# Three places for the x blocks, x1 of group 1 turned later, and the last moments taken sooner, in a GNN, LSTM and attention kernel

## The chip, the cores and the metric

The kernel runs on one core of a Trainium2 chip. The metric is the time of one execution on the device in microseconds (us), the median of several runs. TensorE is called PE in the profile, VectorE DVE, ScalarE ACT, GpSimd POOL and SyncE SP.

## The reference, cut to what matters

The input x is 64 graphs of 128 nodes with 128 features, float32. Two layer-normed residual blocks follow each other.

```python
h = relu(einsum('ts,bsh->bth', adj, x @ Wg0 + bg0))
h = relu(einsum('ts,bsh->bth', adj, h @ Wg1 + bg1))
for p in range(1, 5):                        # windows of 1, 2, 3 and 4 nodes
    wins = h[:, :nw * p, :].reshape(Bv * nw, p, Hd)
    last = lstm_last(Wih[p-1], Whh[p-1], bih[p-1], bhh[p-1], wins)
    h = h.at[:, idx, :].set(last)            # the last node of each window
x = layernorm(x + h)                         # called x1 below
qkv = x @ W                                  # 4 heads of 32
out = softmax(q @ k.T / sqrt(32) + mask) @ v # mask: -inf where adj == 0
x = layernorm(x + out)
```

## The kernel before

The 64 graphs are worked in 16 groups of four (NG = 16, GB = 4), as tiles of 128 x 512. Each engine has its own program, written out by hand, and runs it strictly in order; semaphores tie the programs together. `seen(n)` is a threshold on a counter. There are three stages.

**Graph stage.** PE goes through turns g = 0, 1, 2, ... In turn g it makes AX of group g (`per_graph(AX, x_tile...)`, eight matmul records at L1030, with adj_t), H0 of group g-1 (L1172), U of group g-2 (L1030, out of w1), H1 of group g-3 (L1030) and the first LSTM step, p = 1, of group g-4 (L1035, L1036, L1040: the three products of a number split in two parts). ACT and DVE empty the banks in between (L661, L875, L666, L881, L671), POOL makes low parts (L506). The x blocks come by `load_x` on SP's queue into `x_tile`, two places of 512 columns at the front of `early`; the load of group g waits for `ax_made` of group g-2, since it takes that group's place. The order on SP's queue is: adj, w0, x of group 1, w1, b1_rows, x of 2, Wih[0] (256 KB), x of 3, Wih[1:] (768 KB), Whh (768 KB), then x of 4 and on. ACT's queue brings x of group 0, the biases and wqkv (192 KB). Ahead of H0 of group 1, PE waits for `other_weights_in`, which counts w1, b1_rows and wqkv; DVE waits for the same ahead of `wqk_hi` (L809), which stands in its program before the bias sum of turn 1 (L875). That sum frees the bank into which H0 of group 1 goes.

**LSTM stage.** For p = 2, 3, 4 two streams alternate. A step is an input part on PE (12 products, L1035 to L1040 from seq), a state part (L1118 to L1123 and on, from state), four gate activations on ACT (L629), the cell on DVE (L819, L823, L827), tanh of the cell on ACT (L635) and the new state on DVE (L836, L841, L846). In the last pair of p = 4 its eight steps, numbered 0 to 7, carry the start of the attention stage beside them: sums, residuals and first layer norms of groups 0 to 2, the turning of x1 by four transposes (`turn_x1`, L1195), keys and queries of group 0. `turn_x1(1)` stands on PE in step 7 between the step's input part and its state part; it waits for x1 of group 1, which POOL normalizes (L531). ACT empties that bank by `x1_out(1)` (L692, L693) and then V of group 0 by `values_out(0)` (L702).

**Attention stage.** Slots n = 12, 13, ... (HEAD = 12), one new graph in each. Graph t has its scores on PE (L1246) and mask (L968) and maximum (L976) on DVE in slot 12 + t, the exponentials on ACT (L725) one slot later, transposes (L1256) two later, weighted sums (L1283) three later, and its division and second norm after that. All four score banks belong to one graph at a time: the scores of graph t+1 wait for the mask of graph t. Once in four slots V, K, Q, a turning of x1 and a sum for some group are added. DVE does its part of slots 12, 13 and 14 inside LSTM step 7, between the cell (L827) and the state (L836). The first-norm statistics of group 2 (L902, four graphs, and L907, their moments) lie in slots 12 (graphs 0 and 1) and 13 (graphs 2 and 3), each ahead of that slot's mask (L902) or maximum (L907). In slot 14 DVE makes `shift_of(0, 2)` (L916), which waits for POOL's inverse deviation (L521, L526) of group 2.

**The end.** In the last slots DVE takes the second-norm statistics of graph 62, then divides and adds graph 63 (L956, L962), and then takes the moments of graph 62 (L907). On these POOL's inverse deviation of the first three graphs of the last group waits (L521, L526), then DVE's shift (L916), ACT's `finish` (L773) and the store. The last graph has its own inverse deviation behind that one, and its own shift, normalization (L995) and store.

Of the kernel before, what the change touches and what calls it, by code (L numbers as in the profile page):

```python
# [50 lines left out]
def gnn_lstm_attention(nc, x, adj, Wg0, bg0, Wg1, bg1, Wih, Whh, bih, bhh, Wqkv, out):  # L51
# [41 lines left out]
    with ctx:  # L93
# [52 lines left out]
            return region[:, at * BANK:(at + n) * BANK].rearrange("p (n c) -> p n c", c=BANK)  # L146


        x_tile = part(early, 0, 2)
        ax_sb = part(early, 2, 2)  # L150
        h0_pre = part(early, 4, 1)
        h0 = part(early, 5, 2)
# [61 lines left out]
        wt_hi = sem("wt_hi")  # L214
        wt_lo = counter("wt_lo")

        x_in = [sem(f"x_in_{n}") for n in "01"]
        ax_made = counter("ax_made")
        ax_out = counter("ax_out")
        h0_made = counter("h0_made")  # L220
# [160 lines left out]

            return 2 * s.k + s.stream if s.p == SKIPS and pair.number == 1 else None

        def transfers(turn, later=0):

            return turn.times(8, 8 * later + 16 - 8 * turn.ring(2, later))

        WT = [("ih", 0)] + [(kind, p) for p in range(1, SKIPS) for kind in ("ih", "hh")]
        WT_TURN = {2: [0], 6: [1], 8: [2], 10: [3], 12: [4], 14: [5], 16: [6]}
# [36 lines left out]
        @block.sync  # L426
        def _(sp):
            sp.dma_start(adj_nat[:], adj).then_inc(adj_in, 16)

            def load_x(g):  # L430

                sp.wait_ge(ax_made, seen(g.times(1, -1)))
                sp.dma_start(by_graph(x_tile[:, g.ring(2)]),
                             x[bass.ds(g.times(GB), GB)].rearrange("b t d -> t b d")).then_inc(x_in[g.ring(2)], 16)

            sp.dma_start(w0[:], Wg0).then_inc(weights_in, 16)
            sp.dma_start(by_graph(x_tile[:, 1]), x[GB:2 * GB].rearrange("b t d -> t b d")).then_inc(x_in[1], 16)
            sp.dma_start(w1[:], Wg1).then_inc(other_weights_in, 16)
            sp.dma_start(b1_rows[:], bg1.rearrange("(o d) -> o d", o=1).broadcast_to([128, D])).then_inc(other_weights_in, 16)
            load_x(Turn(2))  # L440
            sp.dma_start(w_nat[:, 0:BANK].rearrange("k (g d) -> k g d", d=D),
                         Wih[0].rearrange("(g k) d -> k g d", g=4)).then_inc(first_lstm_in, 16)
            load_x(Turn(3))
            sp.dma_start(w_nat[:, BANK:4 * BANK].rearrange("k (n d) -> k n d", d=D),
                         Wih[1:SKIPS].rearrange("p (g k) d -> k (p g) d", g=4)).then_inc(lstm_in, 16)
            sp.dma_start(w_nat[:, 4 * BANK:7 * BANK].rearrange("k (n d) -> k n d", d=D),
                         Whh[1:SKIPS].rearrange("p (g k) d -> k (p g) d", g=4)).then_inc(lstm_in, 16)
            for g in turns(sp, 4, 4, NG - 1, NG - 1, 2):
                load_x(g)


            sp.wait_ge(h1_lo, seen(NG))
            for turn in range(NG + 6):
                if turn < NG:
                    sp.wait_ge(resid_made, seen(turn))
                    sp.dma_start(by_graph(x_res), x[turn * GB:(turn + 1) * GB].rearrange("b t d -> t b d")).then_inc(res_in, 16)
                g = turn - 6
                if g >= 0:
                    if g < NG - 1:
                        if g < NG - 2:  # L460
                            sp.wait_ge(out_made, seen(g + 1))
                        else:
                            sp.wait_ge(last_but_one_out, 1)
                        sp.dma_start(out[g * GB:(g + 1) * GB].rearrange("b t d -> t b d"),
                                     by_graph(out_tile[:, g % 3])).then_inc(stored[g % 3], 16)
                    else:
                        sp.wait_ge(last_three_out, 1)
                        sp.dma_start(out[g * GB:B - 1].rearrange("b t d -> t b d"),
                                     by_graph(out_tile[:, g % 3])[:, 0:GB - 1]).then_inc(last_stored, 16)
            for n in range(3):  # L470
                sp.wait_ge(stored[n], seen(16 * len(range(n, NG - 1, 3))))
            sp.wait_ge(last_stored, 32)
# [146 lines left out]
        def _(act):  # L619
# [126 lines left out]
            def lstm_step(s, pair):  # L746
                if s.p < SKIPS or pair.number == 0 or s.first and s.stream == 0:
                    activate_gates(s, pair, step_before(s, pair))
                else:
                    activate_gates(s, pair)  # L750
                if last_pairs_step(s, pair) == 2 * SKIPS - 1:
                    x1_out(1)
                    values_out(0)
                if s.p == SKIPS and pair.number == 1:

                    tanh_of_cell(s)
# [30 lines left out]
        def _(dve):  # L787
# [61 lines left out]
            def lstm_step(s, pair):  # L849


                cell_of(s)
                if s.first and s.stream == 0 and step_before(s, pair):
                    state_of(step_before(s, pair))
                step = last_pairs_step(s, pair)
                if step == 2:
                    residual(0)
                elif step == 3:
                    shift_of(0, 0)
                elif step == 2 * SKIPS - 1:  # L860
                    for n in (HEAD, HEAD + 1, HEAD + 2):
                        attention_slot(n)
                if not (s.last and s.stream == 1) or s.p == SKIPS and pair.number == 1:
                    state_of(s)

# [69 lines left out]
                    moments_of(0, g, b)  # L935

            def attention_slot(n):
                resid_graphs = [(g, b) for g in group_at(n, 4) for b in (0, 1)] + [(g, b) for g in group_at(n, 5) for b in (2, 3)]
                for t in graph_at(n, 4):
                    dve.wait_ge(weighed_made, seen(t + 1))  # L940
                    weighed = bank[:, sums_at(t), 0:HEADS * VW].rearrange("p (h w) -> p h w", h=HEADS)
# [3 lines left out]
                for t in graph_at(n, 5):  # L945
                    dve.wait_ge(y_made, seen(t + 1))
                    stats_of(1, t // GB, t % GB, y[:, t // GB % 3])
                for g, b in resid_graphs:
                    if b == 0:
                        dve.wait_ge(resid_made, seen(g + 1))  # L950
                    stats_of(0, g, b, resid[:, g % 2])
# [16 lines left out]
                    nc.vector.tensor_tensor(by_head(masked[:, t % 2]), bank[:, SCORES:SCORES + HEADS, 0:T],  # L968
                                            rows_of(mask[:], HEADS), ALU.add).then_inc(masked_made, 1)
                for t in graph_at(n, 5):  # L970
                    moments_of(1, t // GB, t % GB)
                for g, b in resid_graphs:
                    moments_of(0, g, b)
                for t in graph_at(n, 0):
# [41 lines left out]
        def _(pe):  # L1016
# [25 lines left out]
            def lstm_step(s, pair=None):  # L1042
                lo_made = None
                if s.first:

                    if s.p == 1:
                        pe.wait_ge(h1_hi, seen(s.done))
                        lo_made = h1_lo, seen(s.done)
                    elif s.p == 2:
                        pe.wait_ge(*low_made(pair.times(4, 2 * s.stream + 2)))  # L1050
                    elif s.p == 3:
                        pe.wait_ge(*low_made(pair.times(4, STEPS_BEFORE[2] + 3 + s.stream)))
                    else:
                        pe.wait_ge(*low_made(pair.times(12, STEPS_BEFORE[3] + 6 + 6 * s.stream)))
                if s.first and s.p > 1 and pair.number == 0:

                    pe.wait_ge(wt_lo, seen(2 * s.p - 1))
                if s.p == 2 and s.first and pair.number == 0:
                    if s.stream == 0:
                        pe.wait_ge(ax_out, seen(NG))  # L1060
                        pe.wait_ge(h0_biased, seen(NG))
                        pe.wait_ge(u_out, seen(NG))
                        pe.wait_ge(h1_out, seen(NG))
                    else:
                        pe.wait_ge(wt_half, seen(len(WT)))
                if s.p == 1 and s.done > NG - 4:
                    input_part_low_last(s, lo_made)
                else:
                    input_part(s, pair, lo_made)
                step = last_pairs_step(s, pair)  # L1070
                if step == 5:
                    turn_x1(0)
                elif step == 6:
                    keys(0)
                    queries(0)
                elif step == 7:
                    turn_x1(1)
                if not s.first:
                    state_part(s, pair)

# [73 lines left out]
            for g in graph_turns(pe):  # L1154
# [5 lines left out]
                if exists(g):  # L1160
                    if g.number == 0:
                        pe.wait_ge(setup_out, 1)
                    pe.wait_ge(x_in[g.ring(2)], transfers(g))

                    pe.wait_ge(ax_out, seen(g.times(1, 0)))
                    per_graph(AX, x_tile[:, g.ring(2)], adj_t[:], ax_made)
                if g.number == 2:
                    pe.wait_ge(other_weights_in, 16 * OTHER_LOADS)
                if exists(g, 1):
# [117 lines left out]
            def beside_lstm(step):  # L1287

                if step == 2:
                    turn_sums(0)  # L1290
                elif step == 4:
                    turn_sums(1)
                elif step == 5:
                    turn_sums(2)
                elif step == 7:
                    values(0)

            lstm_phase(pe, lstm_step_or_two, beside_lstm)
            for n in range(HEAD, SLOTS):
# [24 lines left out]
```

## Time and the profile before

| | |
|---|---|
| time, median of 3 runs (lowest to highest) | 501.76 us (501.38 to 502.29) |
| time of the profiled execution | 503.11 us |
| its span, first to last instruction | 501.4 us |
| PE busy | 482.9 us (96%) |
| DVE busy | 392.4 us (78%) |
| ACT busy | 369.4 us (74%) |
| POOL busy | 222.0 us (44%) |
| mean granted clock of TensorE | 0.992 |

The rows are of one profiled execution, in microseconds from the start of its span. Between the span and that execution's time lie 1.7 us outside any instruction. A matmul record's duration covers its passage through the array, so records overlap, and the distance of two starts tells more than one duration.

### The profile page before, as it was taken

Reading aid. Unit: us, or ns where it says so; the run is one execution under the profiler, and the core shown is the slowest. Engines: PE = TensorE matmul, PEld = TensorE weight load, DVE = VectorE, ACT = ScalarE, POOL = GpSimd, SP = SyncE. Lnnn points to the kernel's source line nnn. Section 1 sums busy time; section 2 is a strip of 40 time slices with the busy share of each in tenths; the row PEclk is TensorE's granted clock in tenths of the full one; section 3 lists DMA queues with packets and bytes.
Section 4 is the critical chain, followed back from the end, with each engine's and each line's share of the span. In section 5 each row is a group of like instructions: output and inputs, shape, how many; then the busy total and the mean of one; then the engine's idle time right before and its main releaser. Section 6 shows DMA issues by size and latency. Waiting matters only on the chain. (4 is left out here: it accounts for less than half of the span.)

```text
span 501.4 us, 10205 instructions
## 1 busy us (share of the span) xinstructions
PE 482.9 (96%) x3284; PEld 416.2 (83%) x3284; DVE 392.4 (78%) x970; ACT 369.4 (74%) x787; POOL 222.0 (44%) x330
## 2 busy tenths in 40 slices
PE   7899999989999999999999999989999999999994
PEld 6788888868888899999878778779888998889884
DVE  1478888777787877777777788898989998889884
ACT  2577777776667666666755645589999999999995
POOL 1246655760000000000000115457999999999855
PEclk9999999999999999999999999989999999999997
DMA  7511210000000000000000000000111221111102
GB/s 180 158 42 46 60 45 1 0 24 1 0 0 2 0 1 2 1 1 0 2 0 2 0 22 22 21 22 24 43 44 44 64 65 44 44 43 44 41 26 65
DMA packets 29973, 15.62 MB, mean 31 GB/s; under 512 B 960, under 2 KB 29920, under 8 KB 29920
## 3 DMA queue, kind: packets, MB, share of 16 engines
q1 hardware_dynamic: 28896, 14.36, 10.0%
q10 hardware_dynamic: 1024, 0.61, 0.5%
q8 instruction: 27, 0.44, 0.3%
q14 instruction: 26, 0.21, 0.1%
HBM read 10.76 MB, written 4.19 MB: 30 GB/s over the span
## 5 line engine op out<-in xcount | busy, mean ns | idle before, releaser
L629 ACT ACTIVATE late<-bank,gate_bias 128x512 f32<-128x512 f32 (+1 forms) x252 | 142.9, 636 | 16.4 <-PE bank L1123 13.1
L560 POOL TENSOR_TENSOR early<-seq_hi,seq_lo 128x512 f32<-128x512 f32 x16 | 21.3, 1330 | 174.4 <-DVE seq_lo L846 174.4
L635 ACT ACTIVATE late<-late 128x512 f32<-128x512 f32 (+1 forms) x72 | 41.9, 582 | 75.4 <-DVE late L827 43.9
L1035 PE MATMUL bank<-seq_hi,wih_hi 128*128 128x512 f32 (+1 forms) x240 | 90.5, 377 | 0.5 <-ACT late L629 0.2
L1040 PE MATMUL bank<-seq_lo,wih_hi 128*128 128x512 f32 (+1 forms) x240 | 88.2, 367 | 0.0
L1036 PE MATMUL bank<-seq_hi,wih_lo 128*128 128x512 f32 (+1 forms) x240 | 87.8, 366 | 0.0
L725 ACT ACTIVATE late<-late,neg_max 128x128 f32<-128x128 f32 x256 | 81.5, 394 | 2.8 <-DVE neg_max L976 1.8
L836 DVE SCALAR_TENSOR_TENSOR late<-late 128x512 f32<-128x512 f32 (+1 forms) x72 | 48.1, 668 | 28.2 <-ACT late L635 17.0
L1283 PEld LDWEIGHTS bank<-early,late 128*128 128x128 f32 x512 | 63.3, 192 | 1.8 <-issue 0.2
L1283 PE MATMUL bank<-early,late 128*128 128x64 f32 x512 | 64.3, 269 | 0.0
L823 DVE SCALAR_TENSOR_TENSOR late<-late 128x512 f32<-128x512 f32 (+1 forms) x72 | 53.3, 740 | 9.3 <-ACT late L629 9.1
L1035 PEld LDWEIGHTS bank<-seq_hi,wih_hi 128*128 128x128 f32 x240 | 45.2, 188 | 9.1 <-ACT late L629 2.0
L1040 PEld LDWEIGHTS bank<-seq_lo,wih_hi 128*128 128x128 f32 x240 | 45.2, 188 | 7.1
L1036 PEld LDWEIGHTS bank<-seq_hi,wih_lo 128*128 128x128 f32 x240 | 45.3, 189 | 6.2
L732 ACT ACTIVATE late<-bank 128x512 f32<-128x512 f32 x64 | 38.1, 595 | 7.7 <-PE bank L1256 4.7
L968 DVE TENSOR_TENSOR late<-bank,mask 128x512 f32<-128x512 f32 x64 | 43.6, 681 | 0.1
L976 DVE TENSOR_REDUCE neg_max<-late 128x4 f32<-128x512 f32 x64 | 43.0, 671 | 0.1
L1256 PE MATMUL bank<-ident,late 128*128 128x128 f32 x256 | 42.4, 289 | 0.3 <-ACT late L732 0.2
L1030 PE MATMUL bank<-adj_t,early 128*128 128x128 f32 x256 | 34.2, 276 | 2.9 <-DMA early<-in_x 2.7
L574 POOL TENSOR_TENSOR late<-late,early 128x128 f32<-128x128 f32 x63 | 28.8, 456 | 17.7 <-DVE late L956 17.4
L489 POOL TENSOR_TENSOR seq_lo<-late,seq_hi 128x512 fp32r<-128x512 f32 x16 | 21.9, 1369 | 32.7 <-DVE seq_hi L841 32.7
L1030 PEld LDWEIGHTS bank<-adj_t,early 128*128 128x128 f32 x256 | 32.0, 192 | 5.2 <-DMA early<-in_x 4.0
(104 smaller groups left out, 1017.1 us busy)
## 6 DMA issues: line engine op xcount, KB each, us to landing
early<-in_x SPq DMA_DIRECT2D x31, 256.0 KB, 2.8
out_x<-late SPq DMA_DIRECT2D x15, 256.0 KB, 2.3
early<-in_L_gnn_Wih SPq DMA_DIRECT2D x1, 768.0 KB, 7.3
early<-in_L_gnn_Whh SPq DMA_DIRECT2D x1, 768.0 KB, 9.0
early<-in_x ACTq DMA_DIRECT2D x1, 256.0 KB, 3.3
early<-in_L_gnn_Wih SPq DMA_DIRECT2D x1, 256.0 KB, 4.2
wqkv<-in_L_gnn_W ACTq DMA_DIRECT2D x1, 192.0 KB, 6.5
out_x<-late SPq DMA_DIRECT2D x1, 192.0 KB, 2.0
```

The costliest lines, as they stand in the source:

```text
L629: nc.scalar.activation(gates[:, s.stream, gate, 0:COLS[s.p]], bank[:, gates_at(s, pair) + gate, 0:COLS[s.p]], ACT.Tanh, bias=gate_bias[:, ...
L725: last = nc.scalar.activation(by_head(prob[:, m])[:, h], by_head(masked[:, m])[:, h], ACT.Exp, bias=neg_max[:, m, h:h + 1])
L823: nc.vector.scalar_tensor_tensor(new, gates[:, stream, GATE_I, 0:c], 1.0, gates[:, stream, GATE_G, 0:c], ALU.add, ALU.mult).then_inc(cell_ ...
L836: nc.vector.scalar_tensor_tensor(state[:, stream, 0:c], gates[:, stream, GATE_O, 0:c], 1.0, tanh_cell[:, stream, 0:c], ALU.add, ALU.mult). ...
L968: nc.vector.tensor_tensor(by_head(masked[:, t % 2]), bank[:, SCORES:SCORES + HEADS, 0:T], rows_of(mask[:], HEADS), ALU.add).then_inc(maske ...
L976: nc.vector.tensor_reduce(neg_max[:, t % 2], by_head(masked[:, t % 2]), AX_X, ALU.max, negate=True).then_inc(max_made, 1)
L1030: last = nc.tensor.matmul(bank[:, out_bank, of(b)], stationary[:, of(b)], moving, start=True, stop=True)
L1035: nc.tensor.matmul(dst, hi, x_hi, start=start, stop=False)
L1036: nc.tensor.matmul(dst, lo, x_hi, start=False, stop=False)
L1040: return nc.tensor.matmul(dst, hi, x_lo, start=False, stop=stop)
L1256: last = nc.tensor.transpose(by_head(bank[:, PROB_T])[:, h], by_head(prob[:, t % 2])[:, h], ident[:])
L1283: last = nc.tensor.matmul(bank[:, sums_at(t), of(h, VW)], by_head(prob_t[:, t % 2])[:, h], v_aug[:, t // GB % 3, t % GB, h], start=True, s ...
```

## The change

`x_tile` gets three places of its own at columns that nothing else uses, and the load of group g waits for AX of group g-3 instead of g-2; group 2's waits for nothing. The load of group 4 moves ahead of the two 768 KB weight loads on SP's queue. `turn_x1(1)` moves on PE from step 7's middle to behind the state part and V of group 0; ACT takes `values_out(0)` before `x1_out(1)`. On DVE the statistics of group 2 no longer lie in slots 12 and 13: all four graphs' statistics and moments stand between slots 13 and 14. The moments of graph 62 are taken right behind its statistics, ahead of the division of graph 63. The number of matmuls, activations, vector operations and transfers stays as it is.

```diff
-        x_tile = part(early, 0, 2)
+        x_tile = part(early, 25, 3)
...
-        def transfers(turn, later=0):
-            return turn.times(8, 8 * later + 16 - 8 * turn.ring(2, later))
+        def transfers(turn):
+            return 16 * (turn.number // 3 + 1)
...
             def load_x(g):
-                sp.wait_ge(ax_made, seen(g.times(1, -1)))
-                sp.dma_start(by_graph(x_tile[:, g.ring(2)]),
-                             x[bass.ds(g.times(GB), GB)].rearrange("b t d -> t b d")).then_inc(x_in[g.ring(2)], 16)
+                if g.number >= 3:
+                    sp.wait_ge(ax_made, seen(g.number - 2))
+                sp.dma_start(by_graph(x_tile[:, g.ring(3)]),
+                             x[bass.ds(g.times(GB), GB)].rearrange("b t d -> t b d")).then_inc(x_in[g.ring(3)], 16)
...
             load_x(Turn(3))
+            load_x(Turn(4))
             sp.dma_start(w_nat[:, BANK:4 * BANK].rearrange("k (n d) -> k n d", d=D),
...
-            for g in turns(sp, 4, 4, NG - 1, NG - 1, 2):
+            for g in turns(sp, 5, 5, NG - 1, NG - 1, 2):
                 load_x(g)
...
                 if last_pairs_step(s, pair) == 2 * SKIPS - 1:
+                    values_out(0)
                     x1_out(1)
-                    values_out(0)
...
                 elif step == 2 * SKIPS - 1:
-                    for n in (HEAD, HEAD + 1, HEAD + 2):
-                        attention_slot(n)
+                    attention_slot(HEAD)
+                    attention_slot(HEAD + 1)
+                    first_statistics(2)
+                    attention_slot(HEAD + 2)
...
-                resid_graphs = [(g, b) for g in group_at(n, 4) for b in (0, 1)] + [(g, b) for g in group_at(n, 5) for b in (2, 3)]
+                resid_graphs = [(g, b) for g in group_at(n, 4) if g >= 3 for b in (0, 1)] + [
+                    (g, b) for g in group_at(n, 5) if g >= 3 for b in (2, 3)]
...
                 for t in graph_at(n, 5):
                     dve.wait_ge(y_made, seen(t + 1))
                     stats_of(1, t // GB, t % GB, y[:, t // GB % 3])
+                    if t == B - 2:
+                        moments_of(1, t // GB, t % GB)
...
                 for t in graph_at(n, 5):
-                    moments_of(1, t // GB, t % GB)
+                    if t != B - 2:
+                        moments_of(1, t // GB, t % GB)
...
-                elif step == 7:
-                    turn_x1(1)
                 if not s.first:
                     state_part(s, pair)
...
                 elif step == 7:
                     values(0)
+                    turn_x1(1)
```

## Rows read from the trace of the kernel before

**Rows 1.** Windows of all engines: busy us, then granted clock, DMA share, GB/s

```profile
20.00:90.00 70.00, 70.00 (x441) 59.26 (x440) 53.48 (x76) 53.95 (x88) 40.56 (x28) 1.00 0.14 39
...
329.00:332.40 3.40, 3.40 (x23) 2.43 (x23) 3.07 (x6) 2.77 (x8) 2.24 (x4) 0.50 0.02 5
...
340.00:490.00 150.00, 150.00 (x1450) 134.62 (x1448) 131.02 (x483) 138.44 (x358) 132.51 (x243) 1.00 0.15 44
```

**Rows 2.** Waits, whole span: us in total, times, longest

```profile
PE bank L1246 <- DVE late L968: 1.4, 1, 1.4
...
PE bank L1030 <- DMA early<-in_x: 2.7, 2, 1.5
```

**Rows 3.** Timeline of PE, graph stage: start, us, then idle before

```profile
10.15 1.16 PE L1030 MATMUL bank<-adj_t,early 128*128 128x128 f32 x8 [1.23 <-DMA early<-in_x]
11.15 1.02 PE L1172 MATMUL bank<-early,w 128*128 128x512 f32 x2
...
18.80 1.16 PE L1030 MATMUL bank<-adj_t,early 128*128 128x128 f32 x8 [1.50 <-DMA early<-in_x]
```

**Rows 4.** Timeline of SP's queue, graph stage: start, us to issue

```profile
8.10 0.37 SPq L433 DMA_DIRECT2D early<-in_x  x1
...
12.85 7.51 SPq L433 DMA_DIRECT2D early<-in_x  x3
```

**Rows 5.** The x loads by tile: us from issue to landing, lowest, median, highest

```profile
DMA to landing us min/median/max: 2.6/2.8/5.9
```

**Rows 6.** Timeline of DVE, graph stage

```profile
9.28 0.29 DVE L809 CAST wqk_hi<-wqkv 128x256 fp32r<-128x256 f32 x1 [2.12 <-DMA wqkv<-in_L_gnn_W]
9.48 0.68 DVE L875 TENSOR_TENSOR early<-bank,b_term 128x512 f32<-128x512 f32 x1
```

**Rows 7.** Timeline of PE, LSTM step 7 and the first slots

```profile
320.92 0.66 PE L1195 MATMUL bank<-ident,early 128*128 128x128 f32 x4 [0.56 <-POOL early L531]
321.33 0.48 PE L1118 MATMUL bank<-state_hi,whh_hi 128*128 128x512 f32 x1
...
328.89 0.73 PE L1246 MATMUL bank<-early 32*128 32x128 f32 x8
...
337.42 0.50 PE L1246 MATMUL bank<-early 32*128 32x128 f32 x8
```

**Rows 8.** Timeline of DVE, step 7 and the first slots

```profile
320.87 1.80 DVE L836 SCALAR_TENSOR_TENSOR late<-late 128x512 f32<-128x512 f32 x1 [0.75 <-ACT late L635]
...
325.45 0.69 DVE L827 SCALAR_TENSOR_TENSOR late<-late 128x512 f32<-128x512 f32 x1
...
327.77 0.48 DVE L902 BATCH_NORM_STATS2 stats<-early 128x6 f32<-128x128 f32 x2
328.17 0.67 DVE L968 TENSOR_TENSOR late<-bank,mask 128x512 f32<-128x512 f32 x1
...
329.68 0.69 DVE L968 TENSOR_TENSOR late<-bank,mask 128x512 f32<-128x512 f32 x1
...
335.89 0.68 DVE L968 TENSOR_TENSOR late<-bank,mask 128x512 f32<-128x512 f32 x1
```

**Rows 9.** Timeline of POOL, step 7 and the first slots

```profile
320.83 1.28 POOL L560 TENSOR_TENSOR early<-seq_hi,seq_lo 128x512 f32<-128x512 f32 x1
...
329.35 1.01 POOL L526 TENSOR_TENSOR rstd<-var_eps,minus_half 128x4 f32<-128x4 f32 x1
```

**Rows 10.** Timeline of DVE and POOL, the end

```profile
495.12 0.29 DVE L902 BATCH_NORM_STATS2 stats<-late 128x6 f32<-128x128 f32 x1
...
495.85 0.18 DVE L907 BATCH_NORM_AGGREGATE moments<-stats 128x2 f32<-128x6 f32 x1
495.97 0.29 DVE L902 BATCH_NORM_STATS2 stats<-late 128x6 f32<-128x128 f32 x1
496.11 0.19 POOL L521 TENSOR_TENSOR var_eps<-moments,eps 128x3 f32<-128x3 f32 x1 [1.01 <-DVE moments L907]
496.30 0.18 DVE L907 BATCH_NORM_AGGREGATE moments<-stats 128x2 f32<-128x6 f32 x1
```

More of the change, by code:

```diff
@@ L215, in gnn_lstm_attention @@
         wt_lo = counter("wt_lo")
-        x_in = [sem(f"x_in_{n}") for n in "01"]
+        x_in = [sem(f"x_in_{n}") for n in "012"]
         ax_made = counter("ax_made")
@@ L1162, in _ @@
                         pe.wait_ge(setup_out, 1)
-                    pe.wait_ge(x_in[g.ring(2)], transfers(g))
+                    pe.wait_ge(x_in[g.ring(3)], transfers(g))
                     pe.wait_ge(ax_out, seen(g.times(1, 0)))
-                    per_graph(AX, x_tile[:, g.ring(2)], adj_t[:], ax_made)
+                    per_graph(AX, x_tile[:, g.ring(3)], adj_t[:], ax_made)
                 if g.number == 2:
```

## The prediction, made before the run

> **What bounds the kernel now.** I read the page first: PE is busy 96% of the span, so only time in which PE stands, or its clock is down, can be had, except at the very end. Next came windows by stage. From 20 to 90 us and from 340 to 490 us PE is busy every microsecond at the full clock (2.4 GHz), while no other engine is [rows 1]: in these two stretches a lead that PE once has stays, and nothing the change does to other engines is paid for as long as they keep up. The waits name what is left: 2.7 us in which PE stood until an x load landed, and 1.4 us for a mask ahead of the scores of graph 1 [rows 2]. The timelines place them. The x waits are 1.23 us ahead of AX of group 2 and 1.50 us ahead of AX of group 4 [rows 3]. Between step 7's input part and its state part PE stood 0.56 us more, for x1 of group 1 [rows 7]. After the mask wait the granted clock was 0.50 (1.2 GHz) from 329 to 332.4 [rows 1]: the scores of graph 2 took 0.73 us there, those of graph 5 at the full clock 0.50 [rows 7]. At the end PE is done and a chain over DVE and POOL sets the time [rows 10].
>
> **Term 1, x of group 4: 1.50.** SP issued this load at 12.85, behind the two weight loads, and it set AX of 4 at 18.80 [rows 3, 4]. It now stands ahead of them and waits for AX of group 1, which released the load at 8.10 [rows 4]. x loads took 2.6 to 5.9 us to land [rows 5], so it lands between 10.7 and 14.0, long before PE is free at 17.30 (18.80 less 1.50). The whole wait goes. What is late next is x of group 5, which takes the place in the queue that 4 had: 12.85 plus at most 5.9 is 18.75. The two turns from 10.15 to 18.80 took 3.6 us each without the wait of 1.50 [rows 3], so AX of 5 comes at 19.9 or later even before the LSTM products that the turn adds. It is hidden. From there PE is full, so the 1.50 is kept.
>
> **Term 2, x of group 2: 0.65 (from -0.1 to 0.95).** AX of 2 could start at 8.92 and be out at 9.9. But H0 of group 1 (11.15) cannot simply come 1.23 sooner: its bank is freed by the bias sum L875, which stands on DVE behind L809, and that one waited until 9.28 for wqkv. L875 ends at 10.16 [rows 6], so H0 can start at about 10.2: 0.95 is the most. What speaks for less is that x of 2 and Wih[0], 256 KB each, are now issued from about 3.2 instead of 6.2 us, beside wqkv. The price of bytes ahead comes from the load of group 4: behind 1.5 MB it took 5.9 instead of the median 2.8, so about 0.5 us for each 256 KB [rows 5]. Both wholly ahead of wqkv make it 1.0 us late and the term -0.1; none ahead leaves 0.95. Both queues are served together and wqkv is issued first, so I take 0.3 late.
>
> **Term 3, step 7 and the first slots: 0.8 (from -0.6 to 1.0).** With the turning gone from the middle, the state part starts 0.97 us sooner (0.56 of waiting and the 0.41 from 320.92 to 321.33) [rows 7]. This alone is worth almost nothing: DVE is still at the state of step 6, whose first instruction took 1.80 us [rows 8], and the cell of step 7 can start only behind it. I count 0 here. The four transposes now lie behind V of group 0, in time in which PE waits for masks; its matmuls are the same in number. What PE waits for is DVE. Graph 1's mask stood behind two pairs of statistics, 0.40 us each by the second (328.17 less 327.77) [rows 8]; the moments ahead of a maximum cost nothing, since a maximum waits for its mask anyway. So the masks of graph 1 end 0.80 sooner, and with them start the scores of graph 2 (328.89) [rows 7], where PE becomes the chain. The statistics are not saved: they stand ahead of the mask of graph 2, which therefore stays at 329.7. The moments of group 2 end some 0.7 us later, and so does POOL's inverse deviation: 329.35 + 1.01 + 0.7 is 331.1 [rows 9]. DVE wants it after mask and maximum of graph 2, each some 0.65, at 331.0, so it waits about 0.1. The mask of graph 4 then comes at 335.9 to 336.0 and ends at 336.7, and the scores of graph 5, before at 337.42, cannot start sooner than that [rows 7, 8]. This caps PE's lead at 0.7 to 0.8, even if the half clock vanished. If it comes again at the same place, the lead of 0.8 passes through it unchanged. Were it to fall on denser work, half of those 3.4 us would be lost, less some 0.3 that waits take up: that is the lower end (0.8 less 1.4). Cover gone means here: if DVE's slots 14 to 16 run later than this by d, the term falls by d.
>
> **Term 4, the last moments: 0.40.** The moments of graph 62 start at 495.85. A moments instruction starts 0.33 after its statistics (495.97 to 496.30), so right behind the statistics of 495.12 it starts at 495.45 [rows 10]. POOL waits for just this (1.01 us idle ahead of 496.11), and shift, finish and store hang on POOL. Graph 63's division, sum, statistics and moments come about 0.23 later; its moments were out at 496.48, and POOL takes them only behind the inverse deviation that began near 496.4, so they are covered. I bound this term between 0.2 and 0.45.
>
> The sum is 1.50 + 0.65 + 0.80 + 0.40 = 3.35 us. It is made against the profiled execution: 503.11 becomes 499.8, its span 501.4 becomes 498.05. That execution lies 1.35 above the median of the runs; from 501.76 the forecast is 498.4, 0.67% faster. About 0.2% (1 us) can be told from no change.
>
> **Rivals.** *a) wqkv is late.* If x of 2 and Wih[0] hold it up by 1 us or more, term 2 is -0.1 or worse: 499.2, or 499.7 at 1.5 us. For it: even without them DVE waited 2.12 us for wqkv [rows 6]. Against it: wqkv is issued ahead of both, so at most what it has not moved by then can be held up.
>
> *b) POOL holds DVE.* The low part of x1 of group 1 (L540) now comes about 1 us sooner, to about 325.6 by my estimate, and the cell's last instruction L827 starts at 325.45 or a little before [rows 8]. What such a meeting costs is seen at 320.87: L836 took 1.80 instead of 0.69 while POOL's L560 ran from 320.83 for 1.28 [rows 8, 9]. DVE's instruction ended when POOL's was over plus half a microsecond. If POOL starts first, by 0.2 us or more sooner than I think, DVE loses 1.1 in the one stretch where it is the chain: term 3 becomes -0.3 and the time 499.5. If DVE starts first, POOL waits and nothing is lost. The Trainium skill (GPSIMD Engine Reference, Specifications) says that GpSimd's SBUF interfaces are shared with VectorE, with contention for instructions that have two SBUF inputs; L827 and L836 are such, and the trace agrees by the 1.80.
>
> *c) The gain in the slots is lost,* because DVE's slots run later or the half clock falls on denser work: term 3 is 0 to -0.6, 499.2 to 499.8.
>
> *d) No gain to be told.* The freed waits return elsewhere in the graph stage, for instance because H0 or H1 then waits for ACT or DVE: only terms 3 and 4 stay, and half of them, 501.1. Against it: ACT and DVE are busy 54 and 53 of 70 us there [rows 1].
>
> *e) Slower.* One mechanism could do it: PE stands longer in one piece ahead of the slots (graph 0's scores come earlier, graph 1's hardly), and the clock stays at 1.2 GHz into the dense stage. Each microsecond at half clock costs half of one, so it decides from 8.7 us more than before (3.35 + 1.0, doubled); with 10 us the time is 503.4. Nothing of this length is in the trace: from 340 to 490 the clock is 1.00 [rows 1].
>
> **How the numbers follow.** My forecast 0.55, a 0.14, b 0.12, c 0.10, d 0.05, e 0.04. Those of a to c still give 499.2 to 499.8. The likeliest case has its own range by terms 2 to 4: 497.6 to 499.2. The range for 8 in 10 reaches 1.7 below, for the 1.4 that term 3 would gain if the half clock vanished and my cap from DVE were too tight, and the 0.3 of term 2; above it takes in a to c: 496.7 to 500.2. Faster by over 0.2% takes in a to c and my forecast, 0.90; within 0.2% d and some of c, 0.06; slower 0.04.
>
> **What the profile after would show.** Right: no wait of PE for x; AX of 4 back to back with H1; H0 of group 1 near 10.5, with L809 at 9.3 to 9.8; the scores of graph 2 near 328.1 less the lead of 2.15 from the graph stage, with the mask of graph 2 hardly moved against the cell of step 7; L916 of group 2 waiting about 0.1; the moments of graph 62 0.33 behind their statistics. Wrong: L809 at 10.3 or later (a), L827 or a mask of over 1.5 us beside L540 (b), the scores of graph 5 less than 0.5 us ahead once the lead is taken off (c), a second stretch at half clock (c, e).

## The result, and the profile after

The changed kernel takes 500.51 us (median of 9 runs, 499.96 to 501.08), against 501.76 for the kernel before (9 runs). The ratio is 0.9969, with a 95% interval of 0.9954 to 0.9983: 1.56 us faster, between 0.85 and 2.3. The forecast was 3.35 us and 498.4; the time lies above the range. The profiled execution of after took 500.16 us with a span of 498.4, so the profiles differ by 3.0 us, twice what the runs do.

**Graph stage.** PE first (start, us, then idle before):

```profile
9.93 1.16 PE L1038 MATMUL bank<-adj_t,early 128*128 128x128 f32 x8 [1.06 <-DMA early<-in_x]
10.93 1.02 PE L1178 MATMUL bank<-early,w 128*128 128x512 f32 x2
...
13.12 1.06 PE L1038 MATMUL bank<-adj_t,early 128*128 128x128 f32 x8
...
15.76 1.95 PE L1038 MATMUL bank<-adj_t,early 128*128 128x128 f32 x16
...
22.26 1.06 PE L1038 MATMUL bank<-adj_t,early 128*128 128x128 f32 x8
```

The queue of SP (start, us to issue), and the landing of the x loads:

```profile
3.20 0.43 SPq L434 DMA_DIRECT2D early<-in_x  x1
...
6.13 2.27 SPq L434 DMA_DIRECT2D early<-in_x  x2
8.45 0.78 SPq L446 DMA_DIRECT2D early<-in_L_gnn_Wih  x1
9.27 2.17 SPq L448 DMA_DIRECT2D early<-in_L_gnn_Whh  x1
```
```profile
DMA to landing us min/median/max: 2.5/2.8/6.7
```

DVE's first cast of the attention weights:

```profile
9.15 0.29 DVE L811 CAST wqk_hi<-wqkv 128x256 fp32r<-128x256 f32 x1 [1.86 <-DMA wqkv<-in_L_gnn_W]
```

AX of group 4 (the second half of the x16 row at 15.76) no longer waits: the 1.50 of [rows 3] is gone, as term 1 had it. x of group 2, however, was issued at 3.20 and used at 9.93, 6.7 us later, the longest landing of any x load in this profile. AX of 2 still waited 1.06 us instead of 1.23, and H0 of group 1 starts at 10.93 instead of 11.15 [rows 3]: in this pair of profiles term 2 is 0.22, not 0.65. wqkv is not later (9.15, before 9.28 [rows 6]), so rival a did not happen. AX of group 5 starts at 22.26, in before at 24.53: a lead of 2.27.

**Step 7 and the first slots.** PE, then DVE, then POOL's low part of x1:

```profile
324.30 0.50 PE L1252 MATMUL bank<-early 32*128 32x128 f32 x8 [1.82 <-DVE late L975]
324.73 1.35 PE L1038 MATMUL bank<-wqkv,early 128*128 128x128 f32 x8
326.01 0.81 PE L1252 MATMUL bank<-early 32*128 32x128 f32 x8
...
333.77 1.08 PE L1289 MATMUL bank<-early,late 128*128 128x64 f32 x8
334.78 0.50 PE L1252 MATMUL bank<-early 32*128 32x128 f32 x8
...
337.53 0.50 PE L1252 MATMUL bank<-early 32*128 32x128 f32 x8
```
```profile
322.95 0.69 DVE L829 SCALAR_TENSOR_TENSOR late<-late 128x512 f32<-128x512 f32 x1
...
324.88 0.68 DVE L975 TENSOR_TENSOR late<-bank,mask 128x512 f32<-128x512 f32 x1
...
327.26 0.65 DVE L975 TENSOR_TENSOR late<-bank,mask 128x512 f32<-128x512 f32 x1
327.95 0.69 DVE L984 TENSOR_REDUCE neg_max<-late 128x4 f32<-128x512 f32 x1
328.74 0.16 DVE L920 SCALAR_TENSOR_TENSOR shift<-moments,rstd 128x4 f32<-128x4 f32 x1
...
333.35 0.27 DVE L963 TENSOR_TENSOR late<-bank,rec 128x128 f32<-128x128 f32 x1
333.54 0.68 DVE L975 TENSOR_TENSOR late<-bank,mask 128x512 f32<-128x512 f32 x1
```
```profile
323.43 1.34 POOL L542 TENSOR_TENSOR x1t_lo<-early,x1t_hi 128x512 fp32r<-128x512 f32 x1 [3.67 <-ACT early L695]
```

The granted clock there (busy us of each engine, then clock, DMA share, GB/s):

```profile
325.00:328.90 3.90, 3.90 (x23) 2.89 (x22) 3.73 (x14) 3.50 (x10) 1.21 (x2) 0.57 0.02 4
```

Times in this stretch are told from the first input product of step 7 (317.24 in before, 314.86 in after), which takes the graph stage's lead off. The scores of graph 2 come at 11.15 instead of 11.65, only 0.50 sooner (at half clock V of group 1 took 1.35 and the scores 0.81), those of graph 5 at 19.92 instead of 20.18, those of graph 6 at 22.67 instead of 22.93. Rival b did not happen: L829 took 0.69, and POOL began 0.48 us after it had begun.

**The end.** DVE and POOL:

```profile
492.47 0.29 DVE L906 BATCH_NORM_STATS2 stats<-late 128x6 f32<-128x128 f32 x1
...
492.80 0.18 DVE L911 BATCH_NORM_AGGREGATE moments<-stats 128x2 f32<-128x6 f32 x1
492.89 0.27 DVE L963 TENSOR_TENSOR late<-bank,rec 128x128 f32<-128x128 f32 x1
493.06 0.19 POOL L523 TENSOR_TENSOR var_eps<-moments,eps 128x3 f32<-128x3 f32 x1 [0.62 <-DVE moments L911]
...
494.25 0.16 DVE L920 SCALAR_TENSOR_TENSOR shift<-moments,rstd 128x3 f32<-128x3 f32 x1 [0.21 <-POOL rstd L528]
```

The same shift in before:

```profile
497.27 0.16 DVE L916 SCALAR_TENSOR_TENSOR shift<-moments,rstd 128x3 f32<-128x3 f32 x1 [0.79 <-POOL rstd L526]
```

The moments start 0.33 behind their statistics, as worked out, and POOL 0.59 behind them instead of 0.99 [rows 10]. From the statistics to the shift it is 1.78 us (492.47 to 494.25) instead of 2.15 (495.12 to 497.27): 0.37 for term 4, forecast 0.40.

So terms 1 and 4 look as forecast and terms 2 and 3 fall short, yet the two profiles differ by 3.0 us and the runs by half of that. Two questions are open: what before's own profile is worth as a base, and what the slots part gave.

### The profile page after: what moved, and what is told of

Its sections match the earlier page's. It is cut to its first block and busy times, and to the rows that moved or that the text cites. A ratio compares the mean times of both kernels' runs of the same rounds, so it can differ in the third digit from the quotient of the medians.

```text
span 498.4 us, 10205 instructions
## 1 busy us (share of the span) xinstructions
PE 482.1 (97%) x3284; PEld 416.0 (83%) x3284; DVE 392.7 (79%) x970; ACT 369.9 (74%) x787; POOL 222.3 (45%) x330
## 5 line engine op out<-in xcount | busy, mean ns | idle before, releaser
L491 POOL TENSOR_TENSOR seq_lo<-late,seq_hi 128x512 fp32r<-128x512 f32 x16 | 21.9, 1368 | 32.6 <-DVE seq_hi L843 32.6
L528 POOL TENSOR_TENSOR rstd<-var_eps,minus_half 128x4 f32<-128x4 f32 (+2 forms) x33 | 33.6, 1018 | 2.6
```

## Experiments

Each ratio is to the kernel before, run beside it; 0.001 is 0.5 us. Where a diff leaves out the line it is cut from the change shown above.

**The kernel before, once more,** unchanged.

> The kernel before, unchanged, for a second profile and its scatter. Theory 1 (the first profile of before was typical, the two profiles differ by the true 3.0 us): span 501.4 again, AX of group 4 waits about 1.5 us, half clock of 3.4 us ahead of the dense stage. Theory 2 (the first profile of before was 1.35 us slower than a usual execution, in a place of its own): span near 500.0, and the place shows, either the x waits (less than 2.7 us in all) or the half clock (absent or on emptier work). Ratio to before 1.000 either way.

1.0003 (0.9993 to 1.0013), span 500.8. Two rows of it, PE's wait for x of group 4, and the stretch that in before was at half clock:

```profile
18.98 1.16 PE L1030 MATMUL bank<-adj_t,early 128*128 128x128 f32 x8 [1.81 <-DMA early<-in_x]
```
```profile
329.00:332.40 3.40, 3.02 (x29) 2.28 (x30) 3.08 (x9) 3.40 (x10) 2.35 (x4) 1.00 0.00 0
```

The half clock of [rows 1] is not there in this execution of the same code, and the x wait is 1.81 instead of 1.50. Scores of graph 6 come 22.29 behind step 7's first product (317.34 to 339.63), not 22.93. Both of the rows on which my terms rested vary from one execution to the next, the half clock by 0.64 us.

**The change in parts:** the three x places alone; step 7 with the slots' order alone; the moments alone.

```
x_only:    x_tile = part(early, 25, 3), x_in "012", load_x(Turn(4)) ahead of Wih[1:]
mid_only:  turn_x1(1) behind values(0); values_out(0) first; first_statistics(2) behind slot HEAD+1
tail_only: moments_of(1, ...) of graph B-2 right behind its statistics
```

> Only the three x places and the load order. By the two profiles 2.27 us of the 3.0 lie here: theory 1 expects 499.5 (ratio 0.9955). Theory 2, if the extra of the first profile lay in the x waits: about 0.9 us, ratio 0.998; if it lay in the half clock: 2.3 us again.

0.9968 (0.9952 to 0.9983): 1.6 us, as much as the whole change.

> Only step 7 and the first slots (turning of x1, order of statistics). By the two profiles 0.38 us: theory 1 expects 501.4 (ratio 0.9992). My prediction had 0.8 (0.9984). If the usual execution of before has no half clock or has it on emptier work, this part can cost instead: up to 1.0 us slower (1.002).

1.0007 (0.9993 to 1.0022): nothing, where 0.8 was forecast.

> Only the moments of graph 62 ahead of the division of graph 63. Both theories 0.35 to 0.40 us, ratio 0.9993, seen in the profile as moments 0.33 behind their statistics and nothing else moved.

1.0015 (0.9999 to 1.0031), no gain to be seen. Its end has the 1.78 us of after, but its profile shows the longest x wait of all, and a stretch at half clock behind it. Four of its twelve executions took 504.3 to 504.7 us, the profiled one among them, the others 500.8 to 502.9; whether the other three met this stretch too is not shown.

```profile
18.51 1.82 PE L1033 MATMUL bank<-adj_t,early 128*128 128x128 f32 x8 [2.31 <-DMA early<-in_x]
20.12 1.92 PE L1175 MATMUL bank<-early,w 128*128 128x512 f32 x2
```
```profile
18.30:21.70 3.40, 3.19 (x10) 2.29 (x11) 0.00 (x0) 0.60 (x1) 0.55 (x1) 0.58 0.07 20
```

Over the five profiles that have the old load order the wait for x of 4 was 0.71, 1.04, 1.50, 1.81 and 2.31 us. AX of group 5 started at 22.9 to 25.9 us (mean 24.25), and at 21.9 to 22.4 in the eight profiles that have the load order of the change (mean 22.2). The x part is worth about 2.1 us by these means and 1.6 by the runs; one execution alone could have said 0.7 or 3.7. The mean of the five waits is 1.47 us. Most of the rest is tail_only's half clock: from AX of 2 to AX of 5 the old order takes 12.6 to 12.9 us beside the wait in four profiles and 14.3 in tail_only, the new one 12.3 to 12.5. That noise is larger than the 0.4 of the moments, so this run leaves them open.

**Which half of the x part?** From the x part: x of 2 back behind AX of 0, or x of 4 back behind the weights.

```diff
 x_order
-                if g.number >= 3:
-                    sp.wait_ge(ax_made, seen(g.number - 2))
+                sp.wait_ge(ax_made, seen(max(g.number - 2, 1)))
 x_early
-            load_x(Turn(4))
-            for g in turns(sp, 5, 5, NG - 1, NG - 1, 2):
+            for g in turns(sp, 4, 4, NG - 1, NG - 1, 2):
```

> The x places and the load of group 4 ahead of the two weight loads; the load of group 2 waits for AX of group 0 as before, so it comes no sooner. If the wait of AX of group 4 is the whole gain of the x part (it was 0.7 to 2.3 us in four profiles of the old order, and x of 2 early gave 0.2): ratio 0.997, executions as close together as with the whole x part. If half of my sum for the graph stage was really x of 2: 0.998 or worse.

> The x places and the early load of group 2, with the load of group 4 behind the two weight loads as before. If x of 4 is the gain: 0.9995 to 1.000, the wait for x of 4 still 0.7 to 2.3 us and the executions still scattered. My prediction had 0.65 us for this part: 0.9987.

Both 0.997 (0.996 to 0.9981). Either half does the whole job, and x_early came out against its expectation. There the wait for x of 4 is gone although that load still stands behind the weights. SP issues it at 9.81, in the five profiles of the old order at 10.9 to 12.85, and Wih[0] was issued some 3 us sooner too; which of the two frees it is not separated (SP's queue, then PE):

```profile
7.71 0.51 SPq L445 DMA_DIRECT2D early<-in_L_gnn_Wih  x1
8.26 1.50 SPq L447 DMA_DIRECT2D early<-in_L_gnn_Whh  x1
9.81 14.14 SPq L434 DMA_DIRECT2D early<-in_x  x5
```
```profile
15.99 1.95 PE L1031 MATMUL bank<-adj_t,early 128*128 128x128 f32 x16
```

AX of group 5 starts at 22.43 and 22.50. Terms 1 and 2 were summed as if separate; they share one slack. AX of 2 itself did not move on average: it starts at 9.3 to 10.3 in the six profiles with its load in the old place (mean 9.83) and at 9.6 to 10.1 in nine with it in the new one (mean 9.84). The 0.22 above belongs to one pair of executions.

**The half clock taken away.** Six matmuls that fill PE's wait ahead of the scores of graph 1, their sums never read, in after (fill_mid), in after without the slots part (fill_nomid) and in before (b_fill); and after without the slots part and without filling (nomid).

```diff
+                    if t == 1:
+                        for _ in range(6):
+                            nc.tensor.matmul(bank[:, PROB_T, 0:T], ident[:], ident[:], start=True, stop=True)
                     pe.wait_ge(masked_made, seen(t))
```

> The changed kernel with six more 128x128 matmuls on PE ahead of the scores of graph 1, where it stands 1.8 us; they only keep PE busy. If the half clock behind that wait is what took the gain of the slots, no execution has it, and the lead over the kernel without the new slot order (the run beside this one) is what term 3 is worth without the clock. By the division of graph 0 on DVE, which the weighed sums of graph 1 wait for, this is at most 0.4 us; by my prediction 0.8.

> The same six matmuls in the kernel that has the x part and the last moments but step 7 and the slots as before, where PE stands 1.4 us there. Compared with the run beside it at equal clock. If the clock was what made the slot part worth nothing: slower than the run beside it by 0.4 us (0.8 by my prediction). If the division on DVE holds both at the same place: equal within 0.1 us from the weighed sums of graph 1 on.

> The kernel before with the six filling matmuls alone. It tells how much of before's time is the half clock ahead of the dense stage: 0.64 us in an execution that has it, by the two profiles of before. If about half of the executions have it, 0.3 us faster, ratio 0.9993; if nearly all have it, 0.9987; the scatter from the wait for x of group 4 stays (500.6 to 503 us).

> The changed kernel without its part for step 7 and the slots: x places and last moments only, nothing filled. If the slot part gains 0.3 to 0.6 us in an execution with the half clock and loses 0.4 in one without, it comes to nothing on average: 500.2, ratio 0.996 to 0.9965, within 0.3 us of the change. If my prediction of 0.8 us for the slot part holds: 0.8 slower than the change, 0.9985.

fill_mid 0.9962 (0.9949 to 0.9976), fill_nomid 0.9957 (0.9943 to 0.997), b_fill 0.9997 (0.9985 to 1.0009), nomid 0.9961 (0.9949 to 0.9973). No filled kernel's profile shows a half clock in the slots. Scores of each graph, in us from the first input product of step 7, by the profiles:

| kernel | slots | half clock | 2 | 3 | 4 | 5 | 6 |
|---|---|---|---|---|---|---|---|
| before | old | yes | 11.65 | 14.64 | 17.88 | 20.18 | 22.93 |
| b1 | old | no | 11.65 | 13.37 | 16.81 | 19.54 | 22.29 |
| nomid | old | no | 11.55 | 13.26 | 16.73 | 19.45 | 22.21 |
| after | new | yes | 11.15 | 14.20 | 17.19 | 19.92 | 22.67 |
| fill_mid | new | no | 10.98 | 13.13 | 16.91 | 19.95 | 22.70 |

The new order is 22.7 with or without the half clock. The old one is 22.2 to 22.3 without it (eight profiles) and 22.9 to 23.25 with it (three: before, tail_only, x_order). So the slots part gains 0.3 to 0.6 in an execution where the old order would have met the half clock, and loses 0.4 in one where it would not. The old order without filling met it in 3 of 7 profiles. On average that is nothing, which is what mid_only measured. b_fill agrees from the other side: to take the half clock from before altogether is worth 0.15 us, at most 0.75.

**Why 22.7.** fill_mid's lead of 0.67 at the scores of graph 2 is gone at those of graph 4, which wait 0.58 us for the mask of graph 3. PE, then DVE:

```profile
331.57 0.50 PE L1256 MATMUL bank<-early 32*128 32x128 f32 x8 [0.58 <-DVE late L975]
...
332.89 0.63 PE L1201 MATMUL bank<-ident,early 128*128 128x128 f32 x4 [0.23 <-DVE early L930]
333.60 1.08 PE L1293 MATMUL bank<-early,late 128*128 128x64 f32 x8
334.61 0.50 PE L1256 MATMUL bank<-early 32*128 32x128 f32 x8
```
```profile
333.18 0.27 DVE L963 TENSOR_TENSOR late<-bank,rec 128x128 f32<-128x128 f32 x1
333.37 0.68 DVE L975 TENSOR_TENSOR late<-bank,mask 128x512 f32<-128x512 f32 x1
```

The same two places in b1 (DVE, PE):

```profile
335.45 0.27 DVE L956 TENSOR_TENSOR late<-bank,rec 128x128 f32<-128x128 f32 x1
```
```profile
335.87 1.08 PE L1283 MATMUL bank<-early,late 128*128 128x64 f32 x8
```

The weighed sums of graph 1 (L1293) wait for DVE's division of graph 0 (L963): they start 0.42 behind it here, 0.42 in after (333.35 to 333.77), and 0.42 in b1 (335.45 to 335.87). The scores of graph 5 follow 1.01 later in all three. The division itself stands at the end of DVE's chain through the slots. It comes 18.11 behind step 7's first product in b1, 18.52 in fill_mid, 18.49 in after: the new order makes DVE 0.4 later, half clock or not. In after the maximum of graph 2 ends behind 327.95 and the shift waits for POOL until 328.74, 0.79 instead of b1's 0.60; and the mask of graph 2 is 0.17 later (12.40 against 12.23). One cause of this is that the moments of all four graphs now stand ahead of that mask, 0.28 us of DVE (326.98 to 327.26), where before they stood ahead of a maximum:

```profile
326.20 0.86 DVE L906 BATCH_NORM_STATS2 stats<-early 128x6 f32<-128x128 f32 x4
326.98 0.36 DVE L911 BATCH_NORM_AGGREGATE moments<-stats 128x2 f32<-128x6 f32 x4
```

The mask of graph 3 is late by as much as the division: it starts at 16.09 in fill_mid and at 15.68 in b1.

**What could keep both gains.** fill_nomid with only the turn moved (f_turn); fill_nomid with the residual's statistics in each slot moved behind the division (f_div); fill_nomid with x of 2 ahead of w1 and the first bias (f_x2); all three (f_all).

```diff
 f_div (DVE, attention_slot)
-                for g, b in resid_graphs:
-                    if b == 0:
-                        dve.wait_ge(resid_made, seen(g + 1))
-                    stats_of(0, g, b, resid[:, g % 2])
                 for t in graph_at(n, 4):
                     dve.wait_ge(rec_made, seen(t + 1))
...
+                for g, b in resid_graphs:
+                    if b == 0:
+                        dve.wait_ge(resid_made, seen(g + 1))
+                    stats_of(0, g, b, resid[:, g % 2])
 f_x2
+            load_x(Turn(2))
             sp.dma_start(w1[:], Wg1).then_inc(other_weights_in, 16)
```

> As the fastest so far (x part, last moments, six filling matmuls, slots as before), with the turning of x1 of group 1 moved as in the change, the order of the statistics as before. If DVE's order alone cost the 0.4 us between the two filled kernels: DVE enters the slots 0.1 us sooner and takes 9.4 us from L827 to the first reciprocal as in the old order (9.9 in the new), so 0.1 us faster than without it, ratio 0.9955. If the moved turning is what costs: near the filled kernel with the whole slot part, 0.9962, with 9.9 us on DVE.

> As the fastest so far, with DVE's statistics of the residual moved behind the division in every slot. If the weighed sums of graph 1 wait for the division of graph 0 (and this is what bounds PE's lead at full clock), the division comes 0.4 us sooner and the weighed sums of graph 1 with it, up to 0.3 us faster. If the scores of graph 5, that is the mask of graph 4, are the bound as I predicted, nothing is gained, since that mask stays.

> As the fastest so far, with the load of group 2 issued ahead of w1 and b1_rows instead of behind them. In the change it was issued 3 us sooner and yet landed at 9.9 instead of 10.1. If it is held up by the slow row broadcasts ahead of it in its queue, it now lands by 7 us, AX of 2 starts at 8.9, and H0 of group 1 at about 10.2 instead of 10.9: 0.5 to 0.7 us faster. If w1 or b1_rows or wqkv come later by as much, nothing is gained.

> All three edits of this call together. If each gives what its theory says: 0.1 + 0.3 + 0.6 us below the fastest so far, ratio near 0.9937; if only the first holds, 0.9955.

f_turn 0.9955 (0.9943 to 0.9968), f_div 0.9948 (0.9936 to 0.9961), f_x2 0.9956 (0.9942 to 0.9969), f_all 0.9942 (0.993 to 0.9955), against fill_nomid's 0.9957. The scores of graph 6 come at 22.17, 22.02, 22.32 and 21.77, fill_nomid's at 22.33. Without the statistics' new place the turn costs nothing and gives up to 0.16; it was the statistics that lost: fill_mid, which differs from f_turn by them alone, stands at 22.70. f_div tests the wait for the division (DVE, then PE):

```profile
332.57 0.29 DVE L956 TENSOR_TENSOR late<-bank,rec 128x128 f32<-128x128 f32 x1
332.77 0.48 DVE L904 BATCH_NORM_STATS2 stats<-early 128x6 f32<-128x128 f32 x2
```
```profile
333.05 1.03 PE L1292 MATMUL bank<-early,late 128*128 128x64 f32 x8
```

With the two statistics (0.40) moved behind it, the division is 0.33 sooner (17.82 against fill_nomid's 18.15), and so, by 0.3, is all that follows on PE. f_x2 gained nothing: its AX of 2 starts at 9.37 without a wait, but a bias is later, PE waits 0.45 for it, and AX of group 5 is only 0.36 sooner (21.92 against 22.28). f_all, at 498.95 us, is 2.9 us under the kernel before (2.25 to 3.5), and by its ratio also under the change (0.9942 against 0.9969), though these two were not run beside each other. The single steps from fill_nomid lie inside each other's intervals; they are told by the profiles, not by the times.

**The moments, once more:** fill_nomid without them.

```diff
-                    if t == B - 2:
-                        moments_of(1, t // GB, t % GB)
```

> The filled kernel with the x part, without the change to the last moments. Next to the one with it (0.9957 and its scatter of 0.6 us): 0.37 us slower by the profiles, 0.9964, if what is seen on DVE and POOL reaches the end; equal if the last stores take it up.

0.9971 (0.996 to 0.9982), median 500.40 against fill_nomid's 499.83: 0.57 us, with an uncertainty of about 0.9. It agrees with the 0.37 of the rows and does not by itself prove it. The profiles together do: from the scores of graph 6 to the end of the span it is 160.7 to 161.0 us in the nine with the moved moments (mean 160.9) and 161.2 to 161.4 in the eight without (mean 161.3).

## Why the prediction was wrong, step by step

- **Term 1 (1.50):** right in mechanism. The wait went, and x of group 5 was hidden. The wait is no constant: it lay between 0.71 and 2.31 us, and that its mean, 1.47, is so near the 1.50 of the one profile is luck.
- **Term 2 (0.65):** mis-sized: 0.22 in the first pair of profiles, nothing by the means over fifteen. I took the loads ahead of wqkv as the danger and let x of 2 land in time by itself. It took 6.7 us from 3.20, where x loads had taken 2.6 to 5.9. My price of bytes ahead, 0.5 us for each 256 KB, came from one landing of 5.9 us; the same load took up to 7.6 in tail_only. And x_order and x_early show that terms 1 and 2 share one slack, so they could not be added.
- **Term 3 (0.80): this step failed;** it measured about nothing. The masks of graph 1 did come 0.9 sooner (324.88), and the mask of graph 4 stayed where I put it: 18.68 behind step 7's first product, before 18.65. But not even the first lead was 0.8: at full clock the scores of graph 1 came 0.48 sooner and those of graph 2 0.67 (fill_mid against b1), since V of group 1 stands between the two on PE. And I took the end of graph 4's mask as the only cap on the scores of graph 5. Between them stands the wait of the weighed sums of graph 1 for the division of graph 0, which goes 0.19 ahead of that mask on DVE. And I took the mask of graph 4 from an execution in which the half clock had made it 0.35 late (b1: 18.30), so that "hardly moved" looked free and was a loss of 0.4. The moments, which I had called free, cost 0.28 us in their new place ahead of a mask. That the lead passes unchanged through a half clock that comes again also failed: of 0.50 at the scores of graph 2, 0.26 was left at those of graph 6. The sign that the prediction gave for rival c, scores of graph 5 less than 0.5 us ahead, was there (0.26). Rival c named this outcome (term 3 at 0 to -0.6) and had 0.10; its time, 499.2 to 499.8, was missed too, as it kept term 2.
- **Term 4 (0.40):** right: 0.37 in the profile, 0.4 by the means over seventeen.
- **The base.** The sum was made against one execution, 1.35 above the median, and moved over to the median as it was. That execution had the half clock, which is 0.64 of those 1.35 by b1's rows; what the rest was is not shown. A gain that consists in taking away what made this execution slow cannot be had from the median too.
- **Sum:** without terms 2 and 3 the forecast would have been 1.90; the whole change gave 1.56 (0.85 to 2.3). By runs the x part gave 1.6 (0.85 to 2.4) and the slots 0, and by the rows the moments gave 0.4. The parts add up within their intervals. How much of x_only's gain is term 1 is not separated further, and why nomid (499.96) and after (500.51) differ by 0.5 is within the intervals.
- Rivals a and b did not happen, nor did d or e.

## What to carry to other kernels

Before a sum is made, profile the same kernel more than once: a wait for a DMA, or a stretch at half clock, that one trace shows may be there in some executions only, and its gain is then a share of its row. Ahead of a move on an engine that sets the pace, list for each instruction of the waiting engine which product of the other it waits for, not only the one named in the chain: here the division stood 0.19 us ahead of the mask I watched. Work moved out of a gap where it was free (moments between a mask and its maximum) is paid where it lands.

## What the runs showed of the hardware

- The half clock in the slots came behind a wait of 1.39 us of PE in 3 of 7 executions of the old order, and behind 1.8 us in both unfilled ones of the new. Six 128x128 matmuls in the wait, and it was absent in all eight filled profiles.
- A 256 KB x load issued at 3.20 us beside the weights landed 6.7 us later, where the median is 2.8. The Trainium skill (DMA: Bandwidth & Descriptors, Arbitration) has each DMA engine serve its queues in turn, a packet at a time. The trace fits this: wqkv, 192 KB on ACT's queue, was in at 9.15 us, before x of 2. But no run here separates the turns from the bytes ahead in its own queue.
- SP's issue of the 768 KB Whh load took between 1.42 and 3.75 us in the five profiles of the old load order, and the x load behind it was issued at 10.9 to 12.85. The issue did not set when that load was in: issued at 10.89 it landed 7.6 us later (tail_only), issued at 12.85 it landed 5.9 later (before).
- Half clock was also seen in the graph stage, once: behind the longest wait of PE there, 2.31 us, the clock was 0.58 from 18.3 to 21.7.
